# A two-layer graph kernel on one core: the first half of batch 0's adjacency product no longer asks for the whole adjacency, and its head is put in a new order

## The chip, the core and the metric

The kernel runs on one core of one Trainium2 chip. The metric is the device time of one execution in microseconds (us). The kernel before was timed three times: median 1860.45 us, lowest 1859.78, highest 1862.21.

## The reference, cut to what matters

```python
x: (16, 1024, 512) float32      adj: (1024, 1024) of 0.0 and 1.0, 3% ones
# layer 0
h   = relu(layernorm(x))
hw  = h @ W
e   = leaky_relu(s1[:, :, None] + s2[:, None, :]) * adj      # s1, s2 = hw @ a1, hw @ a2
att = softmax(e, axis=2)
x   = x + elu(att @ hw + beta * hw)
# layer 1
h   = relu(layernorm(x))
y   = adj @ h
x   = x + (y @ weight + bias)
```

The kernel computes each product from two float16 parts per factor, hi + lo, so that it keeps float32 accuracy: three products (hi·hi, hi·lo, lo·hi) stand for one. In `y = adj @ h` the low part of adj is zero when adj is exact in float16, as it is here; the kernel finds that out on the chip and skips the product with the low part.

## The kernel before, in words

**Tiles.** N = 1024 rows of a batch are eight tiles of 128 rows (T = 8); the 512 channels are four blocks of 128 (K = 4). TH = 4 is half of the tiles, and a "half" is 512 rows.

**Stages.** Each batch goes through these groups of matmuls on TensorE (PE), eight of each: `ATT`, `GW`, `Y`, `OUT`. For the first two batches ("weights first") `ATT` holds h @ W, one tile of 12 matmuls each, on h tiles turned by DMA transposes (`TURN_H0`), and `GW` holds att @ hw, 24 matmuls each, on attention rows turned by `TURN`. For later batches `ATT` is att @ h (24 matmuls each) and `GW` multiplies by W (12 each). `Y` is adj @ h: for each half of the rows, four blocks of channels, 16 matmuls each (8 with h's hi part, 8 with its lo part). `OUT` is y @ weight, 12 each. Every group of four writes the four PSUM banks `sums`, and a group may start on a bank when the group before has been emptied from it (`bank_free`, `emptied`).

**Order.** Nothing in the program is dynamic. Each operation has a due time in a table (`Times`, lines 54 to 298), in slots, 1121 to a batch. A program run ahead of time made these tables. Each engine's code walks through the slots and emits what is due; so the tables fix only the order of the instructions on each engine and in SP's DMA queue, and semaphores set the real times. The rows after the first one of a table are due times from the start of the kernel, for batches 0 to 3: the head. The first row is the repeating order of the loop over the batches 4 to 15. For TensorE, what is due in a slot is emitted matmul groups first (`group`), then `start`, then `step`; an earlier slot stands ahead of a later one.

**The adjacency.** In the head the kernel turns adj once and keeps it: `adjT_hi` and `adjT_lo`. Tile n of adj is loaded to a stage (`LOAD_STAGE`, SP, L594), its absolute sums are taken (`SUM_ADJ`, ScalarE, L735), from the sums of four tiles come power-of-two scales (`SCALE_ADJ`, VectorE, L902 to L906), then its hi part (`ADJ_HI`, ScalarE, L739), its lo part (`ADJ_LO`, VectorE, L912), the sum of the lo part's absolute values (`SUM_LOW`, ScalarE, L743), and two DMA transposes (`TURN_ADJ`, SP, L598). The stages are four places inside `h1_hi` and `h1_lo`, tile n in place n % 4, so h1 of batch 0 must not be written before all eight low sums are taken (L797's wait at H1_HI 0 and L691's at H1_LO 0, `low_summed` >= 8). The hi and lo rows lie in yT_hi and yT_lo, four tiles at a time; tile n + 4 waits there for tile n's transposes.

**The low-part answer.** `MOST_LOW` (VectorE, L916) takes the largest of the eight low sums in each partition, `PEAK_LOW` (TensorE, L1024) spreads it through `s2_rows[0]`, `INEXACT` (VectorE, L854 and L919) makes 0 or 1 of it. Ahead of Y of batch 0 TensorE calls `adj_low` (L1034 to L1042): it waits for all eight tiles of adj to be turned and for the answer, and loads it to a register. Each block of Y then branches on that register around the eight matmuls with `adjT_lo`.

**Y of batch 0, first half.** It is split: the "early" part is 32 matmuls (four blocks, the tiles 0 to 3 of h, hi and lo) and needs only four tiles of h1; the rest, 8 matmuls per block, needs all eight.

```python
if b.first and n == 0:
    adj_low()
early = (b.first or b.last) and half == 0
if early and n == 0:
    pe.wait_ge(h1_lo_ready, b.count(T, TH))
    for d_early in range(K):
        bank_free("y", b, half, d_early)
        y_terms(d_early, half, range(TH), start=True)
```

Names in the trace: PT is the buffer of turned tiles, `h_hi` and `h_lo` stand for h0_hi, h1_hi and their lo parts; in a row "out<-in" of a matmul the moving operand stands first.

Of the kernel before, what the change touches and what calls it, by code (L numbers as in the profile page):

```python
# [31 lines left out]
class Times:  # L32
# [9 lines left out]
    def of(self, b):  # L42
# [3 lines left out]
        if isinstance(b.number, int) and b.number >= BATCHES - 2:  # L46
# [14 lines left out]
STATS0 = Times([27, 38, 45, 57, 118, 209, 311, 334],  # L61
# [4 lines left out]
RSTD0 = Times([140, 419],  # L66
              [102, 262],
              [413, 949],
              [1359, 1694],
              [2391, 2760])  # L70
SHIFT0 = Times([81, 383],
               [118, 281],
               [448, 970],
               [1374, 1706],
               [2426, 2778])
RELU0 = Times([66, 91, 262, 334, 411, 485, 528, 582],
# [4 lines left out]
H0_HI = Times([126, 276, 370, 410, 508, 559, 564, 675],  # L81
# [4 lines left out]
H0_LO = Times([310, 312, 368, 448, 465, 491, 562, 792],  # L86
# [4 lines left out]
DOTS = Times([96, 124, 244, 372, 452, 462, 480, 486],  # L91
# [64 lines left out]
             at_end=([], [0, 3, 27, 61]))  # L156
RECIP = Times([1543],
              [792],
              [1919],
              [2857],  # L160
              at_end=([], [22]))
# [1046 lines left out]
```

## Time and profile before

| what | value |
|---|---|
| median of 3 runs | 1860.45 us (1859.78 to 1862.21) |
| the profiled execution, its time | 1864.37 us |
| its span in the profile | 1862.5 us |
| granted TensorE clock, mean over the span | 0.995 |
| TensorE matmul (PE) busy | 1797.4 us, 97% |
| VectorE (DVE) busy | 1451.8 us, 78% |
| ScalarE (ACT) busy | 1048.5 us, 56% |
| GpSimd (POOL) busy | 791.2 us, 42% |
| DMA engines | 52.8% of 16 engines' span by queue q1 |

The span is that of the profiled execution; 1.9 us lie around it in its own time, and that time stands 3.9 us over the median. PE's busy time is modelled from its pipelined matmuls, so the place of its idle time says more than its sum. SP issues all DMAs in one queue, in order; a row "SPq" is one issue, and its duration is the time the queue took for it.

### The profile page before, as it was taken

To read this page: it belongs to the slowest core of one execution; us is meant where nothing else is said; L and a number is where in the kernel's file an instruction comes from. 1 tells how busy PE (TensorE), PEld (TensorE's weight loads), DVE (VectorE), ACT (ScalarE), POOL (GpSimd) and SP (SyncE) were. 2 spreads that over 40 slices of the span, in tenths; PEclk is the share of its full clock that TensorE was granted. 3 is DMA by queue.
4 is the path that set the end of the run, shared out by engine and by line. 5 is a ranking of instruction groups with operands and counts; after the bars stand their busy time and mean duration, and the time that the engine had idled before them with its cause. 6 is when DMAs were issued, how large, how long until landed. Compare 5 with 4: busy or idle time off the path is not lost.

```text
span 1862.5 us, 26217 instructions
## 1 busy us (share of the span) xinstructions
PE 1797.4 (97%) x8331; PEld 820.0 (44%) x8331; DVE 1451.8 (78%) x2461; ACT 1048.5 (56%) x1600; POOL 791.2 (42%) x648
## 2 busy tenths in 40 slices
PE   3877999999999999999999999999999999999999
PEld 1333444444444444444444444444444444444444
DVE  7988988887877878887887878877887787877342
ACT  5877665656646456564655646456564556646231
POOL 2255244543536435253443535435253443536141
PEclk9998999999999999999999999999999999999999
DMA  6987944646454572654646364462654546454301
GB/s 203 218 172 171 223 127 115 158 97 167 111 137 134 127 181 59 163 148 107 160 110 158 109 142 131 124 181 59 160 152 106 161 97 166 112 141 122 78 23 46
DMA packets 379635, 249.33 MB, mean 134 GB/s; under 512 B 313040, under 2 KB 313040, under 8 KB 379472
## 3 DMA queue, kind: packets, MB, share of 16 engines
q1 hardware_dynamic: 379472, 247.27, 52.8%
q8 instruction: 88, 1.44, 0.3%
q14 instruction: 75, 0.61, 0.1%
HBM read 138.15 MB, written 33.55 MB: 92 GB/s over the span
## 4 chain that ended last, share of the span: by engine, by line
PE 83%; DVE 5%; issue 3%; ACT 2%; POOL 2%; SPq 2%; DMA 1%; DVEq 0%; POOLq 0%; ACTq 0%
PE sums L1054 60%; PE sums L1060 11%; PE sums L1066 11%; DVE stats_of L1006 1%; SPq L621 1%; POOL h_lo L691 1%; SPq L598 1%; PE s_rows L1024 1%; POOL x L684 1%; DVE elu L935 1%; POOL x L697 0%; DVE gT_lo L930 0%; DVE shift L878 0%; DVE probs L974 0%; DVE rows_lo L953 0%
## 5 line engine op out<-in xcount | busy, mean ns | idle before, releaser
L1054 PE MATMUL sums<-PT,h_hi 128*128 128x512 f16 x1792 | 533.0, 379 | 0.2
L1054 PE MATMUL sums<-PT,h_lo 128*128 128x512 f16 x896 | 339.6, 379 | 0.0
L703 POOL TENSOR_TENSOR h_lo<-h,h_hi 128x512 f16<-128x512 f32 x128 | 169.2, 1322 | 395.7 <-ACT h_hi L812 395.6
L684 POOL TENSOR_TENSOR x<-x,elu 128x512 f32<-128x512 f32 x124 | 164.6, 1331 | 364.5 <-DVE elu L937 190.6
L1054 PEld LDWEIGHTS sums<-PT,h_hi 128*128 128x128 f16 x1792 | 174.8, 98 | 212.7 <-issue 2.0
L1060 PE MATMUL sums<-adjT_hi,h_hi 128*128 128x512 f16 x1024 | 244.1, 380 | 13.3 <-POOL h_lo L691 10.9
L1066 PE MATMUL sums<-adjT_hi,h_lo 128*128 128x512 f16 x1024 | 243.9, 380 | 0.0
L691 POOL TENSOR_TENSOR h_lo<-h,h_hi 128x512 f16<-128x512 f32 x128 | 165.5, 1296 | 119.0 <-ACT h_hi L797 119.0
L1054 PE MATMUL sums<-w_hi,yT_hi 128*128 128x512 f16 x512 | 194.0, 379 | 0.0
L1054 PE MATMUL sums<-w_lo,yT_hi 128*128 128x512 f16 x512 | 194.0, 379 | 0.0
L1054 PE MATMUL sums<-w_hi,yT_lo 128*128 128x512 f16 x512 | 194.0, 379 | 0.0
L953 DVE SCALAR_TENSOR_TENSOR rows_lo<-probs,scale,rows_hi 128x1024 f16<-128x1024 f32 x120 | 160.2, 1335 | 32.9 <-ACT rows_hi L772 25.9
L801 ACT ACTIVATE h<-x,shift,rstd 128x512 f32<-128x512 f32 x124 | 100.0, 807 | 137.2 <-DVE shift L878 117.2
L759 ACT ACTIVATE elu<-sums,z_rows 128x512 f32<-128x512 f32 x128 | 87.4, 684 | 149.8 <-PE sums L1054 146.1
L1054 PE MATMUL sums<-w_hi,gT_hi 128*128 128x512 f16 x448 | 169.8, 379 | 1.7 <-DVE gT_lo L930 1.7
L697 POOL TENSOR_TENSOR x<-x,bias_rows 128x512 f32<-128x512 f32 x124 | 170.1, 1383 | 0.0
L1054 PE MATMUL sums<-w_hi,gT_lo 128*128 128x512 f16 x448 | 169.8, 379 | 0.0
L1054 PE MATMUL sums<-w_lo,gT_hi 128*128 128x512 f16 x448 | 169.8, 379 | 0.0
L974 DVE SCALAR_TENSOR_TENSOR probs<-s_rows,s,probs 128x1024 f32<-128x1024 f32 x120 | 153.4, 1278 | 14.1 <-ACT probs L788 12.7
L817 ACT ACTIVATE h<-x_in,shift,rstd 128x512 f32<-128x512 f32 x120 | 95.7, 807 | 121.0 <-DVE s L999 61.8
L1060 PEld LDWEIGHTS sums<-adjT_hi,h_hi 128*128 128x128 f16 x1024 | 99.9, 98 | 131.9 <-POOL h_lo L691 11.6
L1066 PEld LDWEIGHTS sums<-adjT_hi,h_lo 128*128 128x128 f16 x1024 | 100.4, 98 | 121.4 <-issue 1.1
(131 smaller groups left out, 2908.2 us busy)
## 6 DMA issues: line engine op xcount, KB each, us to landing
adj_in<-in_adj_dram SPq DMA_DIRECT2D x128, 512.0 KB, 4.1
x<-in_x_dram SPq DMA_DIRECT2D x124, 256.0 KB, 3.2
out_dram<-x SPq DMA_DIRECT2D x124, 256.0 KB, 2.5
x_in<-in_x_dram SPq DMA_DIRECT2D x120, 256.0 KB, 3.6
h_hi<-in_adj_dram SPq DMA_DIRECT2D x4, 512.0 KB, 4.9
PT<-rows_hi SPq DMA_TRANSPOSE x128, 3.5
PT<-rows_lo SPq DMA_TRANSPOSE x128, 3.3
h_lo<-in_adj_dram SPq DMA_DIRECT2D x4, 512.0 KB, 5.7
```

What stands on the lines that cost most here:

```text
L684: pool.tensor_tensor(x1_of(b, n), x1_of(b, n), elu[:, n % 2, :], ALU.add).then_inc(x1_ready, 1)
L691: pool.tensor_tensor(h1_lo[:, n, :], h1[:, n % 2, :], h1_hi[:, n, :], ALU.subtract)\
L697: pool.tensor_tensor(x1_of(b, n), x1_of(b, n), bias_rows[:, :], ALU.add).then_inc(x1_bias_ready, 1)
L703: pool.tensor_tensor(h0_lo[:, b.parity, n, :], h0_of(b, n), h0_hi[:, b.parity, n, :], ALU.subtract)\
L759: act.activation(elu[:, n % 2, :], sums[n % 4][:, :], ACT.Exp, scale=z_rows[:, b.parity, n:n + 1])\
L801: act.activation(h1[:, n % 2, :], x1_of(b, n), ACT.Relu, bias=shift1[:, n:n + 1], scale=rstd1[:, n:n + 1]).then_inc(h1_ready, 1)
L817: act.activation(h0_of(b, n), x1[:, n, :] if b.first else x_in[:, n % 4, :], ACT.Relu, bias=shift0[:, n:n + 1], scale=rstd0[:, n:n + 1]).t ...
L953: dve.scalar_tensor_tensor(rows_lo[:, n % 2, :], probs_of(b, n), p_scale, rows_hi[:, n % 2, :], ALU.mult, ALU.subtract).then_inc(rows_lo_r ...
L974: dve.scalar_tensor_tensor(own, s2_rows[b.parity][:, :], s1[:, b.parity, n:n + 1], own, ALU.add, ALU.max)\
L1054: last = pe.matmul(bank, stationary, moving, start=(j == 0), stop=(j == len(pairs) - 1))
L1060: pe.matmul(sums[d][:, :], h1_hi[:, j, cols], adjT_hi[:, j, rows], start=(start and j == tiles[0]), stop=False)
L1066: last = pe.matmul(sums[d][:, :], h1_lo[:, j, cols], adjT_hi[:, j, rows], start=False, stop=(stop and j == tiles[-1]))
```

## The change

The steady rows of all tables (the loop's order) and the tail's rows are the same. Every row of the head is new, and with it the order on all five queues. Around the adjacency:

- Y of batch 0 waits, for each half of its rows, only for the four tiles of adj that belong to the half; the load of the answer (now one per half, in two registers) stands behind the early part for the first half.
- `MOST_LOW`, `PEAK_LOW` and `INEXACT` are done twice, once for four low sums each.
- The tiles 4 to 7 of adj go through two places (1, 3, 1, 3) in place of four, and their scales come in two groups of two. h1_hi 0 to 3 and h1_lo 0 to 3 of batch 0 may then be written when three low sums are taken; the tiles 4 to 7 of h1 wait for all eight.
- yT_hi of batch 0 waits for the transposes of tiles 4 to 7.
- The first spread of batch 2 (`SPREAD` 0 of batch 2, on TensorE) shares `s2_rows[0]` with the answers; it waits for both answers in place of one.

```diff
@@ tables, number of due time in slots; only what the text speaks of @@
-LOAD_X   batch 0 [0, 4, 20, 41, 50, 58, 62, 66],   batch 1 [70, 75, 180, 313, 545, 634, 716, 771]
+LOAD_X   batch 0 [27, 55, 73, 82, 96, 105, 151, 160], batch 1 [188, 216, 225, 286, 662, 671, 819, 854]
-LOAD_X   batch 2 [1119, 1175, 1230, 1259, 1395, 1489, 1571, 1575]
+LOAD_X   batch 2 [1162, 1192, 1266, 1301, 1495, 1499, 1556, 1594]
-DOTS     batch 2 [1430, 1482, 1511, ...]
+DOTS     batch 2 [1430, 1519, 1588, ...]
-SPREAD   batch 2 [1569, 1571, 1669, 1697, ...]
+SPREAD   batch 2 [1471, 1707, 1736, 1816, ...]
-Y        batch 0 [1431, 1448, 1465, 1483, 1500, 1534, 1573, 1608]
+Y        batch 0 [1474, 1491, 1508, 1526, 1543, 1578, 1612, 1647]
-ATT      batch 1 [..., 1253, 1279],  batch 2 [2279, ...]
+ATT      batch 1 [..., 1327, 1358],  batch 2 [2320, ...]
-TURN     batch 2 [2074, 2100, 2180, 2211, ...]
+TURN     batch 2 [2115, 2149, 2224, 2258, ...]
-LOAD_A = [12]
+LOAD_A = [0]
-LOAD_W = [8, 24, 28, 45]
+LOAD_W = [18, 36, 46, 64]
-LOAD_BIAS = [210]
+LOAD_BIAS = [769]
-W_LO = [205, 466]
+W_LO = [270, 551]
-LOAD_STAGE = [54, 353, 597, 642, 975, 1004, 1033, 1038]
+LOAD_STAGE = [197, 295, 464, 625, 1018, 1067, 1173, 1196]
-SUM_ADJ = [201, 401, 655, 825, 1045, 1062, 1093, 1110]
+SUM_ADJ = [321, 376, 701, 728, 1083, 1107, 1219, 1237]
-SCALE_ADJ = [869, 1124]
+SCALE_ADJ = [752, 1121, 1251]
-TURN_ADJ = [950, 979, 1008, 1042, 1205, 1234, 1268, 1293]
+TURN_ADJ = [967, 1037, 1086, 1111, 1331, 1364, 1423, 1448]
-SUM_LOW = [955, 972, 998, 1021, 1175, 1193, 1205, 1217]
+SUM_LOW = [897, 972, 1029, 1053, 1159, 1178, 1298, 1326]
-MOST_LOW = [1308]
+MOST_LOW = [1083, 1369]
-PEAK_LOW = [1311]
+PEAK_LOW = [1199, 1384]
-INEXACT = [1325]
+INEXACT = [1259, 1449]
-TURN_H0 batch 1 [811, 837, 889, 1067, 1093, 1123, 1149, 1179]
+TURN_H0 batch 1 [863, 889, 915, 1136, 1214, 1240, 1275, 1305]
@@ memory and semaphores @@
+        adj_stage = adj_places + [adj_places[k] for k in (1, 3, 1, 3)]
+        adj_stage_before = {4: 1, 5: 3, 6: 4, 7: 5}
+        adj_groups = [range(0, 4), range(4, 6), range(6, 8)]
-        adj_turned = [sem(f"adj_turned{k}") for k in range(4)]
+        adj_turned = [sem(f"adj_turned{k}") for k in range(T)]
@@ SP @@
                     if n >= 4:
-                        sp.wait_ge(low_summed, n + 1 - 4)
+                        sp.wait_ge(low_summed, adj_stage_before[n] + 1)
@@ GpSimd, H1_LO, and the same on ScalarE, H1_HI @@
-                    if b.first and n == 0:
-                        pool.wait_ge(low_summed, T)
+                    if b.first and n in (0, TH):
+                        pool.wait_ge(low_summed, T if n else 3)
@@ VectorE @@
-                for _ in tiles_at(MOST_LOW, time):
-                    dve.wait_ge(low_summed, T)
-                    dve.tensor_reduce(peak[:, 2:3], low_sums[:, :], AX.X, ALU.max).then_inc(peak_ready, 1)
+                for half in tiles_at(MOST_LOW, time):
+                    dve.wait_ge(low_summed, TH * half + TH)
+                    dve.tensor_reduce(peak[:, 2 + half:3 + half], low_sums[:, TH * half:TH * half + TH], AX.X, ALU.max)\
+                        .then_inc(peak_ready, 1)
@@ TensorE @@
-            def adj_low():
-                if low:
-                    return
-                pe.wait_ge(w_split, 2)
-                for turned in adj_turned:
-                    pe.wait_ge(turned, 64)
-                pe.wait_ge(inexact_ready, 1)
-                low.append(pe.value_load(inexact[0:1, 0:1], min_val=0, max_val=1))
+            def adj_low(half):
+                pe.wait_ge(inexact_ready, half + 1)
+                low.append(pe.value_load(inexact[0:1, half:half + 1], min_val=0, max_val=1))
@@ TensorE, Y @@
-                    if b.first and n == 0:
-                        adj_low()
+                    if b.first and d == 0:
+                        pe.wait_ge(w_split, 2)
+                        for turned in adj_turned[TH * half:TH * half + TH]:
+                            pe.wait_ge(turned, 32)
                     early = (b.first or b.last) and half == 0
                     if early and n == 0:
...
                             y_terms(d_early, half, range(TH), start=True)
+                    if b.first and d == 0:
+                        adj_low(half)
@@ TensorE, SPREAD @@
                         if isinstance(b.number, int) and b.number == 2:
-                            pe.wait_ge(inexact_ready, 1)
+                            pe.wait_ge(inexact_ready, 2)
@@ TensorE, PEAK_LOW @@
-                    pe.wait_ge(peak_ready, 1)
+                    pe.wait_ge(peak_ready, half + 1)
                     pe.wait_ge(leaky_ready, T)
-                    spread(s2_rows[0], 0, peak[:, 2:3]).then_inc(low_spread, 1)
+                    at_least(pe, inexact_ready, half)
+                    spread(s2_rows[0], half, peak[:, 2 + half:3 + half]).then_inc(low_spread, 1)
```

## Rows read from the trace of the kernel before

**Rows 1.** Windows: stretch, its length, then busy us of PE, PEld, DVE, ACT, POOL; clock, DMA share, GB/s.
```profile
0.00:154.00 154.00, 96.60 (x412) 42.21 (x413) 131.19 (x270) 114.10 (x171) 61.09 (x57) 0.94 0.86 199
154.00:500.00 346.00, 346.00 (x1608) 158.23 (x1608) 288.22 (x483) 208.63 (x318) 148.83 (x121) 1.00 0.59 146
```

**Rows 2.** Timeline of TensorE around the start of Y of batch 0.
```profile
142.92 0.32 PE L1024 MATMUL s_rows<-ident,peak 128*128 128x128 f32 x1
...
153.92 1.86 PE L1060 MATMUL sums<-adjT_hi,h_hi 128*128 128x512 f16 x4 [10.67 <-POOL h_lo L691]
```

**Rows 3.** Line 1042, the load of the answer: durations in ns, then start times.
```profile
L1042 PEldq TENSOR_LOAD <-inexact x1: 489/489/489, 152.9 to 152.9; - x1
```

**Rows 4.** Timeline of SP's queue: the last transpose of adj, tile 7, lo part.
```profile
149.86 1.31 SPq L598 DMA_TRANSPOSE adjT_lo<-yT_lo  x1
```

**Rows 5.** The chain that ended last, in order of time: start, us, what.
```profile
153.92 1.86 PE sums L1060 x4
...
162.51 0.86 PE sums L1060 x4
...
169.42 1.73 PE sums L1060 x8
```

**Rows 6.** Line 1062, the branch on the answer, in Y of batch 0.
```profile
L1062 PEldq COMPARE_BRANCH  x8: 202/212/344, 159.3 to 177.7; - x8
```

**Rows 7.** Timeline of SP's queue: first attention transpose, last transpose of h0 of batch 1.
```profile
57.41 1.23 SPq L621 DMA_TRANSPOSE PT<-rows_hi  x1
...
134.94 1.26 SPq L630 DMA_TRANSPOSE PT<-h_lo  x1
```

**Rows 8.** Windows: before the first transpose, SP's full stretch, and what is left to Y.
```profile
0.00:20.00 20.00, 1.32 (x7) 1.35 (x8) 8.88 (x26) 4.66 (x4) 2.25 (x9) 1.00 0.80 288
...
57.40:136.20 78.80, 65.37 (x285) 28.24 (x284) 72.64 (x132) 62.96 (x97) 28.63 (x22) 0.94 0.96 200
136.20:154.00 17.80, 5.98 (x27) 2.59 (x28) 14.25 (x27) 17.57 (x29) 16.16 (x14) 0.80 1.00 204
```

**Rows 9.** Timeline of DVE, first column sum, first of the dots, last h_lo before Y.
```profile
8.11 0.69 DVE L888 CUSTOM_DVE_ANT_0 junk<-h_hi,elu 128x512 f16<-128x512 f32 x1 [3.55 <-DMA elu<-in_L_gnn_a_dram]
...
24.86 0.68 DVE L996 CUSTOM_DVE_ANT_0 junk<-h,v_rows 128x512 f16<-128x512 f32 x1
...
146.32 0.66 DVE L927 SCALAR_TENSOR_TENSOR h_lo<-sums,h_hi 128x512 f16<-128x512 f32 x1
```

**Rows 10.** Tile adj_in, its DMAs from 130 to 160 us: issue to landing, shortest, median, longest.
```profile
DMA to landing us min/median/max: 3.1/4.6/5.7
```

**Rows 11.** Timeline of DVE: one LEAKY, one MASK, and the answer's first instruction.
```profile
138.93 1.28 DVE L974 SCALAR_TENSOR_TENSOR probs<-s_rows,s,probs 128x1024 f32<-128x1024 f32 x1
...
140.37 1.21 DVE L980 CUSTOM_DVE_ANT_0 probs<-probs,adj_in 128x1024 f32<-128x1024 f32 x1
...
144.26 0.26 DVE L854 TENSOR_REDUCE peaks<-s_rows 128x1 f32<-128x128 f32 x1
```

**Rows 12.** Timeline of DVE and, last, of POOL, where one meets the other.
```profile
87.94 2.20 DVE L953 SCALAR_TENSOR_TENSOR rows_lo<-gT_hi,scale,rows_hi 128x1024 f16<-128x1024 f32 x1 [0.23 <-ACT rows_hi L772]
...
95.55 1.27 DVE L953 SCALAR_TENSOR_TENSOR rows_lo<-gT_lo,scale,rows_hi 128x1024 f16<-128x1024 f32 x1
...
87.79 1.27 POOL L684 TENSOR_TENSOR x<-x,elu 128x512 f32<-128x512 f32 x1 [3.29 <-DVE elu L937]
```

**Rows 13.** Timeline of DVE: the five instructions of SCALE_ADJ, first and last.
```profile
93.47 0.16 DVE L902 TENSOR_SCALAR adj_sums<-adj_sums 128x4 f32<-128x4 f32 x1
...
94.16 0.22 DVE L906 TENSOR_SCALAR o_scales<-adj_pow,scale 128x4 f32<-128x4 f32 x1
```

**Rows 14.** Timeline of SP's queue: the last of the four turned rows that ATT of batch 2 needs.
```profile
242.87 1.33 SPq L621 DMA_TRANSPOSE PT<-rows_lo  x1
```

**Rows 15.** Timeline of TensorE: last matmul of GW of batch 1, first of ATT of batch 2.
```profile
245.89 0.38 PE L1054 MATMUL sums<-h_hi,PT 128*128 128x512 f16 x1
246.27 0.59 PE L1054 MATMUL sums<-PT,h_hi 128*128 128x512 f16 x2
```

More of the change, by code:

```diff
@@ L56 @@
 LOAD_X = Times([2, 21, 122, 136, 138, 197, 247, 288],
[4 rows of a table removed]
[4 rows of a table added]
 STATS0 = Times([27, 38, 45, 57, 118, 209, 311, 334],
[4 rows of a table removed]
[4 rows of a table added]
 RSTD0 = Times([140, 419],
[L67 to L70, printed above, removed]
+              [134, 233],
+              [437, 967],
+              [1372, 1721],
+              [2319, 2723])
 SHIFT0 = Times([81, 383],
[L72 to L75, printed above, removed]
+               [150, 293],
+               [455, 998],
+               [1385, 1745],
+               [2402, 2732])
@@ L289 @@
-TURN_ADJ = [950, 979, 1008, 1042, 1205, 1234, 1268, 1293]
-SUM_LOW = [955, 972, 998, 1021, 1175, 1193, 1205, 1217]
-MOST_LOW = [1308]
-PEAK_LOW = [1311]
-INEXACT = [1325]
-TURN_H0 = [[153, 184, 241, 283, 327, 398, 443, 473],
-           [811, 837, 889, 1067, 1093, 1123, 1149, 1179]]
+LOAD_A = [0]
+LOAD_BETA = [92]
+LOAD_W = [18, 36, 46, 64]
+LOAD_W2 = [114]
+LOAD_BIAS = [769]
+COLUMNS = [47, 66, 75, 93, 101, 126, 143, 152]
+COLUMNS_SPREAD = [160]
+ROWS = [198]
+BETA_IDENT = [211]
+BETA_SCALES = [159]
@@ L351, in live, with run @@
         return {s: Batch(pair, r - s) for s in range(STAGES)}
-    def run(eng, iteration, before_loop=None):
+    def run(eng, iteration):
         def edge(r):
@@ L492, in two_layers @@
         w_summed = sem("w_summed")
-        stage_loaded = [sem(f"stage_loaded{k}") for k in range(4)]
+        stage_loaded = [sem(f"stage_loaded{k}") for k in range(T)]
         adj_summed = sem("adj_summed")
@@ L763, in step @@
                     act.wait_ge(y_done, b.count(T, n + 1))
+                    if b.first and n == 0:
+                        for turned in adj_turned[TH:]:
+                            act.wait_ge(turned, 32)
                     act.activation(yT_hi[:, d, half * HALF:(half + 1) * HALF], sums[d][:, :], ACT.Copy,
@@ L793, in step @@
                     act.wait_ge(h1_ready, b.count(T, n + 1))
-                    if b.first and n == 0:
-                        act.wait_ge(low_summed, T)
+                    if b.first and n in (0, TH):
+                        act.wait_ge(low_summed, T if n else 3)
                     act.activation(h1_hi[:, n, :], h1[:, n % 2, :], ACT.Copy).then_inc(h1_hi_ready, 1)
@@ L898, in start @@
                                              hi[:, :, :].rearrange("p k c -> p (k c)"), ALU.mult, ALU.subtract).then_inc(w_split, 1)
-                for group in tiles_at(SCALE_ADJ, time):
-                    tiles, before = slice(4 * group, 4 * group + 4), 5 * group
-                    dve.wait_ge(adj_summed, 4 * group + 4)
+                for k in tiles_at(SCALE_ADJ, time):
+                    tiles, before = slice(adj_groups[k].start, adj_groups[k].stop), 5 * k
+                    dve.wait_ge(adj_summed, adj_groups[k].stop)
                     dve.tensor_scalar(adj_sums[:, tiles], adj_sums[:, tiles], TINY, None, ALU.max).then_inc(adj_scaled, 1)
@@ L1061, in y_terms @@
                 if stop:
-                    with pe.If(low[0] > 0):
+                    with pe.If(low[half] > 0):
                         for j in range(T):
@@ L1118, in group @@
                     half, d = divmod(n, K)
-                    if b.first and n == 0:
-                        adj_low()
+                    if b.first and d == 0:
+                        pe.wait_ge(w_split, 2)
+                        for turned in adj_turned[TH * half:TH * half + TH]:
+                            pe.wait_ge(turned, 32)
                     early = (b.first or b.last) and half == 0
@@ L1166, in start @@
                     last.then_inc(v_spread, 1)
-                for _ in tiles_at(PEAK_LOW, time):
-                    pe.wait_ge(peak_ready, 1)
+                for half in tiles_at(PEAK_LOW, time):
+                    pe.wait_ge(peak_ready, half + 1)
                     pe.wait_ge(leaky_ready, T)
-                    spread(s2_rows[0], 0, peak[:, 2:3]).then_inc(low_spread, 1)
+                    at_least(pe, inexact_ready, half)
+                    spread(s2_rows[0], half, peak[:, 2 + half:3 + half]).then_inc(low_spread, 1)
             def iteration(batches):
@@ L1179, in iteration @@
                         step(batches[stage], SLOTS * stage + slot)
-            run(pe, iteration, adj_low)
+            run(pe, iteration)
 _INS = ["x", "adj", "L0_gnn_W", "L0_gnn_a", "L0_gnn_beta", "L1_gnn_weight", "L1_gnn_bias"]
```

126 lines of the change are left out of this document (60 added, 66 removed), and 180 rows, old and new, of tables (ADD_X, ATT, DIAGONAL, DOTS).

## The prediction, made before the changed kernel ran

> **What bounds the kernel now.** I read the table of windows first. After 154 us TensorE has no idle time for 346 us, before it 57.4 of 154 us are idle [rows 1]. So the span is the time at which Y of batch 0 starts, plus matmuls that the change leaves as they are, plus a tail that it doesn't touch. A microsecond by which Y starts earlier is a microsecond of the span, as long as everything that feeds TensorE behind it can follow.
>
> What holds Y? TensorE idles from the spread of the answer at 142.9 to 153.92, and the row names POOL's h_lo [rows 2]. The code says otherwise: the early part needs four tiles of h1_lo, not the eighth. Line 1042, the load of the answer, starts at 152.9 and matmuls follow at 153.92, so all semaphores were there at 152.9, and the load costs 1.0 us [rows 3]. The last transpose of adj was issued at 149.86 and took the queue until 151.17 [rows 4]; it is what landed last. Y of batch 0 waits for tiles 4 to 7 of adj, though its first half doesn't read them. That wait is what the change removes.
>
> **The chain behind the start.** From 153.92 the early part takes until 162.51, the rest of the first half until 169.42 [rows 5]. The early part is 32 matmuls; two blocks' worth later run at 0.216 us each (0.86 for four), so 6.9 us would do: 1.7 us go to the first eight, which run at half the rate. The engine had idled 10.7 us before.
>
> **Step 1, the wait for tiles 4 to 7 goes (a gain), and what is late next.** I looked in TensorE's new order for what stands ahead of Y. There is the first spread of batch 2: due at 1471, Y at 1474, and the early part is emitted in Y's slot, so behind the spread. In the order before, that spread was due at 1569, behind Y's sixth block. The spread needs the first dots of batch 2 (VectorE, due 1430) and, by its changed wait, both answers (VectorE, due 1449). So even the first half of Y now waits for the answer on tiles 4 to 7, only through another instruction. The next late thing is therefore the second answer on VectorE; I call its time G. Y's early part starts 0.2 us behind G.
>
> **Step 2, the load of the answer (nothing).** It costs 1.0 us in front of an idle array [rows 3]. Now both loads stand behind matmuls. The branch ahead of the lo part of Y's first block runs at 159.3 [rows 6], while the matmuls behind it start at 163.4 (after the four hi ones from 162.51 [rows 5]): the sequencer is some 4 us ahead of the array. That covers the load, if its semaphores are set. For the first half they are; for the second, tiles 4 to 7 must be turned some 15 us after G, by an order that puts their last transposes before G. If the cover is gone, each load costs up to 1.0 us; bounds 0 to 2.0, I take 0, since the row with the branch is the nearest.
>
> **Step 3, G by SP's queue.** SP issues without a gap worth naming from 57.41 to 136.2 [rows 7]: 20 pairs of transposes and 17 loads. The same stretch after, up to the last transpose of h0 of batch 1, holds the same 20 pairs, one tile of adj less (it is loaded earlier) and three small loads more, so 19 loads. Two more issues add 0.9 us to 78.8. Its start is the first attention tile, on VectorE; VectorE had 11.1 of its first 20 us idle [rows 8], since the x tiles stood ahead of a and W. With these first its column sums, which began at 8.11 [rows 9], begin some 3 us earlier and no longer stop for the fourth W tile; up to the first attention tile its list is as long as before (the second W_LO moved behind it, one MASK and one h_lo before it). Not all of it arrives; I take 1.4 us, SP's stretch from 56.0 to 135.7. Behind that: the pair of adj tile 4 (2.5), the issue of an adj tile (0.5), its landing 4.6 [rows 10], MASK 1.2, LEAKY 1.2 [rows 11], the dots 1.5 (two instructions of 0.7 [rows 9]), the diagonal 0.3 and the answer 0.4: 12.1 us. G is 147.8.
>
> **Step 4, G by VectorE's work.** VectorE finished the last h_lo of batch 1 at 146.9 [rows 9]. Up to the second answer its new list holds beyond that one MASK, two LEAKYs, one pair of dots, one more SCALE_ADJ (0.9 us [rows 13]), one more largest sum and one more answer: 6.5 us, 153.4. Against that it regains 4.8 of the 11.1 us at the start, and of the 9.7 idle us between 57.4 and 154 [rows 8] between none and 3, those in which it waited for the late tiles of adj. G is 145.6 to 148.6. The two routes meet; I take 148.0, and since they take turns in holding each other, 145.5 to 151 as its bounds.
>
> These sums use durations without interference. The same rows_lo instruction took 2.20 us while POOL added x and 1.27 us else [rows 12]. The Trainium skill (SBUF — State Buffer, section "Who interferes with whom") says that GpSimd and VectorE share a port pair as an exclusive lock, and the loser fully blocks; by that rule alone each of the 36 POOL operations between 57.4 and 154 could cost VectorE a microsecond. The row shows one that did. As the before kernel had the same meetings, its 9.7 us outside busy time and its stretched instructions already carry them, and I add nothing.
>
> **Step 5, from G to the second half of Y.** Start 148.2; early part 8.6 as before (ATT of batch 1 ends some 6 us ahead, so the array is idle first, as it was, and I keep the 1.7 us of slow matmuls); h1_lo's eighth tile is due within 1 us of G, so it is there at 156.8; the rest of the first half 6.9. The second half starts at 163.7 against 169.42 [rows 5]: 5.7 us earlier. Tiles 4 to 7 of adj have their last transposes due at G's time, so they land by 153.
>
> **Step 6, what comes after.** The order behind Y is as before up to a few places. One of them has no room: ATT of batch 2 needs four turned tiles. SP's issue of the last took until 244.2 [rows 14], and ATT starts at 246.27, 0.16 us behind the last GW matmul's place [rows 15]. The first of these four waits in SP's queue for GW's fourth tile on TensorE, so this race is run anew wherever GW stands. In the new order SP has eight loads between and around the four pairs where it had four, four times 0.45 us of issue, but fewer right ahead of them. Bounds: nothing (the two cancel) to 3 us (four transfers of 256 KB more at the rows' rate, plus the wait for the last rows_lo); I take 0.7, near the lower end, since the loads have only changed sides.
>
> **Step 7, priced at nothing.** The third SCALE_ADJ, second MOST_LOW and PEAK_LOW are in step 4. Two stage places in place of four make tiles 6 and 7 wait for low sums 5 and 6; what hides it is that SP's queue is full anyway. If that cover goes, see the second rival. The wait of yT_hi for tiles 4 to 7 comes after 160 us, when they are long turned. The loop and the tail are unchanged.
>
> **Sum.** 5.7 - 0.7 = 5.0 us off. The profiled execution, 1864.37, would be 1859.4; it stands 3.9 us over the median, so against 1860.45 the forecast is **1855.4 us**. G's bounds and the other terms give this case 1852 to 1860.
>
> **Rivals.**
> 1. *Y starts with the due times.* If VectorE keeps them, the second answer comes at 144 to 145 (1452 slots of 0.099 us, by Y's 35 slots for 16 matmuls of 3.46 us [rows 5], and a little for the start), and nothing else is late: 8 to 9 us off, 1852 or a little less. For it: VectorE's regained start. Against: no head before was as fast as its due times (Y's second half was due at 1500, 149 us, and came at 169.42). A chance of 0.1.
> 2. *Slower: the two places.* The load of adj tile 6 stands in SP's queue and waits for low sum 5, with the transposes of tiles 4 to 7 of h0 of batch 1 behind it. From there to the second answer it is 27.8 us (158 slots, 15.7, of queue up to the end of the last transpose, 12.1 behind it). G reaches 153.7, where all gain is gone, when that low sum ends at 125.9. Due it is at 116. The chain to it, landing of tile 5, sum, scales, hi, lo, low sum, is 11 us on engines that are over 80% busy [rows 8]. Each further microsecond is one on the span: at 131 the time is 1865. A chance of 0.12 for slower.
> 3. *The gain is given back at ATT of batch 2 or behind it.* VectorE is 83% busy from 154 to 500 [rows 1]; if the last rows_lo or the loads make ATT late by 3 to 5 us, the time is 1858.5 to 1861. For it: there was no slack [rows 14, 15]. A chance of 0.23.
> 4. The forecast: 0.55.
>
> **Range.** 80%: 1851.0 to 1861.0. About 0.2%, 3.7 us, is what a measurement can tell. The forecast's case lies mostly beyond it (G up to 149.5), rival 1 wholly: faster 0.57. The rest of the forecast's case and most of rival 3: same 0.31. Slower 0.12.
>
> **What would show it.** Right: TensorE's first spread of batch 2 just ahead of the first L1060-like matmul at 147 to 149; slow matmuls at first; no gap at Y's second half; idle time before 154 us down by 5 to 6 us. Wrong: matmuls of Y before the spread of batch 2 (step 1); SP waiting at a stage load for ScalarE (rival 2); a gap at ATT of batch 2 (rival 3); a gap of 1 us where the answer is loaded (step 2).

## The result, and the profile after

The changed kernel is slower: median 1870.07 us of six runs (1867.97 to 1872.20), beside 1860.27 for the kernel before. The ratio of the runs is 1.0048, with a 95% interval of 1.0038 to 1.0058. That is 8.9 us more (the two medians are 9.8 apart), against a forecast of 5.0 us less. The profiled execution took 1868.69 us, its span is 1866.9 at a mean clock of 0.993.

Windows of the kernel after, the two stretches of [rows 1]:

```profile
0.00:154.00 154.00, 97.83 (x414) 43.01 (x415) 137.16 (x282) 112.19 (x170) 58.84 (x56) 0.94 0.81 197
154.00:500.00 346.00, 341.12 (x1575) 155.60 (x1574) 284.11 (x467) 205.79 (x314) 145.31 (x122) 0.99 0.58 143
```

Up to 154 us TensorE does hardly more than before (97.8 us for 96.6), though VectorE does 6 us more. And the stretch that had no idle time now has 4.9 us of it. Two places answer for this. The first is the start of Y; timeline of TensorE, then the chain that ended last, answering to [rows 2] and [rows 5]:

```profile
145.17 0.32 PE L1033 MATMUL s_rows<-ident,peak 128*128 128x128 f32 x1
153.32 0.45 PE L1033 MATMUL s_rows<-ident,s 128*128 128x128 f32 x1 [7.83 <-DVE inexact L927]
```
```profile
153.76 1.75 PE sums L1064 x4
...
162.25 0.86 PE sums L1064 x4
...
169.16 1.73 PE sums L1064 x8
```

The spread of batch 2 stands ahead of Y and waits for the second answer. It runs at 153.32, and Y's second half starts at 169.16, 0.26 us earlier than in [rows 5]. No idle time stands at either load of the answer.

The second place is the attention matmuls of batch 2, which in [rows 15] followed without a gap. Timeline of TensorE, then of SP's queue, which issues the last two of the four tiles they need (see [rows 14]):

```profile
250.78 1.01 PE L1058 MATMUL sums<-PT,h_hi 128*128 128x512 f16 x2 [4.88 <-DVE elu L946]
...
273.95 1.89 PE L1064 MATMUL sums<-adjT_hi,h_hi 128*128 128x512 f16 x8
```
```profile
240.64 1.80 SPq L623 DMA_TRANSPOSE PT<-rows_hi  x1
242.49 3.51 SPq L623 DMA_TRANSPOSE PT<-rows_lo  x1
246.11 1.24 SPq L623 DMA_TRANSPOSE PT<-rows_hi  x1
247.39 1.33 SPq L623 DMA_TRANSPOSE PT<-rows_lo  x1
```

The releaser named, VectorE's elu, is not the one. The elu instruction that ended just before them (250.72) empties the bank of the matmul group of tile 6. The first attention group needs the bank of tile 4, and that elu had ended at 245.89. What these matmuls also need is four turned tiles. The last was issued until 248.72 and landed at 250.53, 0.25 us ahead of them; in all the kernels below that wait here, and in the kernel before, the same 0.24 to 0.25 us lie between this landing and the first attention matmul. The second row of TensorE's timeline is Y of batch 1. From 250.78 to there it is 23.17 us, where the kernel before takes 20.71 (246.27 to 266.98). Granted clock of that stretch in the kernel after (stretch, length, PE busy with its count, clock, DMA share, GB/s):

```profile
226.00:246.00 20.00, 19.90 (x93) 1.00 1.07 251
250.80:262.00 11.20, 11.20 (x41) 0.78 0.01 1
262.00:273.90 11.90, 11.90 (x57) 1.00 0.25 88
```

After 4.88 us of idle time the engine runs part of 11 us at the lower of its two levels (1.2 in place of 2.4 GHz): 41 matmuls where 52 fit at the full clock (see e7). So Y of batch 1 stands at 273.95 in place of 266.98, 7.0 us later: 0.3 us less at Y, 4.9 of waiting, 2.5 of slow matmuls. The spans of the two profiled executions differ by 4.4 us only; the one before lost 0.6 us of TensorE in each of four stretches of 200 us of the loop, the one after in one. The ratio of all runs says 8.9. What lies between 7.0 and 8.9 isn't settled.

### The profile page after: what moved, and what is told of

The parts are those of the page before. It is cut to its first block, busy times and chain, and to the rows that moved or that the text cites. A ratio compares the mean times of both kernels' runs of the same rounds, so it can differ in the third digit from the quotient of the medians.

```text
span 1866.9 us, 26238 instructions
## 1 busy us (share of the span) xinstructions
PE 1800.0 (96%) x8332; PEld 821.8 (44%) x8332; DVE 1459.8 (78%) x2469; ACT 1047.3 (56%) x1600; POOL 787.2 (42%) x648
## 4 chain that ended last, share of the span: by engine, by line
PE 88%; DVE 7%; ACT 1%; issue 1%; DMA 1%; POOL 1%; SPq 0%; DVEq 0%; POOLq 0%; ACTq 0%
PE sums L1058 64%; PE sums L1064 12%; PE sums L1070 12%; PE s_rows L1033 1%; DVE stats_of L1015 1%; DVE elu L944 1%; DMA adj_in<-in_adj_dram 1%; DVE elu L946 1%; DVE rows_lo L962 1%; DVE junk L1008 1%; DVE stats_of L994 0%; DVE junk L1005 0%; POOL h_lo L694 0%; DMA PT<-rows_lo 0%; DVE yT_lo L919 0%
## 5 line engine op out<-in xcount | busy, mean ns | idle before, releaser
L694 POOL TENSOR_TENSOR h_lo<-h,h_hi 128x512 f16<-128x512 f32 x128 | 167.5, 1311 | 126.0 <-ACT h_hi L804 125.9
L983 DVE SCALAR_TENSOR_TENSOR probs<-s_rows,s,probs 128x1024 f32<-128x1024 f32 x120 | 153.6, 1280 | 14.3 <-ACT probs L795 12.9
L779 ACT ACTIVATE rows_hi<-probs,scale 128x1024 f16<-128x1024 f32 x120 | 136.8, 1140 | 36.2 <-DVE probs L970 34.6
L989 DVE CUSTOM_DVE_ANT_0 probs<-probs,adj_in 128x1024 f32<-128x1024 f32 x120 | 149.8, 1248 | 8.0 <-DMA adj_in<-in_adj_dram 3.8
```

The costliest lines, as they stand in the source:

```text
L694: pool.tensor_tensor(h1_lo[:, n, :], h1[:, n % 2, :], h1_hi[:, n, :], ALU.subtract)\
L779: act.activation(rows_hi[:, n % 2, :], probs_of(b, n), ACT.Copy, scale=p_scale)\
L983: dve.scalar_tensor_tensor(own, s2_rows[b.parity][:, :], s1[:, b.parity, n:n + 1], own, ALU.add, ALU.max)\
L989: dve.tensor_tensor_reduce(own, own, adj_in[:, n % 2, :], 1.0, -HUGE, ALU.mult, ALU.max, top[:, n:n + 1])\
```

## The experiments

All ratios are to runs of the kernel before on the same chip, with 95% intervals; 0.001 is 1.9 us. "After" is the changed kernel; e1 and so on are variants of it or of the kernel before, described below. "Y, 2nd part" is the start of the 8 matmuls per block that need all of h1, "ATT 2" that of batch 2's attention matmuls, "Y 1" that of Y of batch 1; the last two have TensorE's wait ahead of them in brackets. Where no wait stands ahead of Y's second part, its start is that of the chain. All times are of the profiled execution, in us.

| kernel | Y, 2nd part | ATT 2 | Y 1 | ratio |
|---|---|---|---|---|
| before | 162.51 | 246.27 (0) | 266.98 (0) | 1 |
| after | 162.25 | 250.78 (4.88) | 273.95 (0) | 1.0048 (1.0038 to 1.0058) |
| e1 | 155.04 | 244.94 (4.28) | 267.34 (0) | 1.0008 (0.9999 to 1.0017) |
| e6 | 161.64 | 248.78 (3.49) | 271.18 (0) | 1.0026 (1.0015 to 1.0037) |
| e4 | 167.99 | 257.01 (5.27) | 279.86 (0) | 1.0078 (1.0064 to 1.0092) |
| e3 | - | 249.68 (1.35) | 276.67 (6.11) | 1.0063 (1.0049 to 1.0076) |
| e13 | 155.94 | 243.86 (2.44) | 270.81 (4.39) | 1.0030 (1.0019 to 1.0041) |
| e5 | 156.51 | 241.38 (0.95) | 267.24 (4.98) | 1.0019 (1.0010 to 1.0027) |
| e7 | 156.24 | 242.39 (2.23) | 265.23 (1.96) | 0.9992 (0.9984 to 1.0001) |
| e2 | 153.58 | 244.04 (1.04) | 264.76 (0) | 0.9990 (0.9981 to 0.9999) |
| e2b | 152.94 | 241.70 (1.17) | 262.42 (0) | 0.9988 (0.9979 to 0.9997) |
| e2c | 152.43 | 240.34 (1.86) | 262.07 (0.85) | 0.9993 (0.9984 to 1.0002) |
| e2d | 153.98 | 241.33 (0.17) | 262.96 (0.74) | 0.9982 (0.9973 to 0.9992) |
| e9 | 164.15 | 247.74 (0) | 268.46 (0) | 1.0006 (0.9997 to 1.0014) |

e1, e5, e7 and e13 are the same kernel up to Y and show 155.04 to 156.51. "After" and e3 are the same kernel up to Y too, and in them the spread of batch 2 ran at 153.32 and at 155.15. So single executions scatter by up to 1.8 us there, and less than that is read from ratios alone.

**e1: the spread late.** The kernel after with one due time changed.

```diff
-SPREAD   batch 2 [1471, 1707, ...]
+SPREAD   batch 2 [1580, 1707, ...]
```


> The kernel after with one due time changed: the first spread of batch 2, which waits for both answers, stands behind the second block of Y's second half (1580) in place of ahead of Y (1471). Theory A (the spread's wait for the second answer held Y): the early part starts when its banks are free, 146.3 to 148.8 us in place of 153.8; the second part at 155.5 to 156.5 in place of 162.25 (h1_lo of eight tiles ends at 155.5), the second half of Y at 163 to 164.5 in place of 169.16. Theory B (something else ended last too): Y stays within 1 us of 153.8. For the whole time: if the stall ahead of batch 2's attention matmuls (4.9 us in the kernel after) only grows by what Y gains, 1868 to 1870; if those tiles follow, 1864 to 1866. I expect A and a total of 1867 to 1870.

One changed number takes 7.4 us off (1.0048 to 1.0008). Timeline of TensorE in e1:

```profile
145.33 1.02 PE L1064 MATMUL sums<-adjT_hi,h_hi 128*128 128x512 f16 x4 [0.36 <-DVE h_lo L936]
...
155.04 1.04 PE L1064 MATMUL sums<-adjT_hi,h_hi 128*128 128x512 f16 x4 [2.64 <-POOL h_lo L694]
...
244.94 1.01 PE L1058 MATMUL sums<-PT,h_hi 128*128 128x512 f16 x2 [4.28 <-DVE elu L946]
```

Y starts when its banks are free, 8.4 us earlier. In this execution the matmuls behind the wait of 2.64 us ran slowly (clock 0.85 from 155.0 to 166.2), so the second half of Y starts 5.4 us earlier, at 163.6. What I had not expected: the wait ahead of the attention matmuls did not grow. They come 5.8 us earlier, with a wait of 4.3 us ahead of them, nearly as long as before.

**e6: the answer sooner.** The kernel after, spread still early, with two entries of VectorE's order moved.

```diff
-DOTS     batch 2 [1430, ...]
+DOTS     batch 2 [1402, ...]
-INEXACT = [1259, 1449]
+INEXACT = [1259, 1403]
```


> The kernel after, its spread of batch 2 still ahead of Y, with two entries of VectorE's order moved forward: the dots of batch 2's tile 0 (1402 in place of 1430) and the second answer (1403 in place of 1449), both now ahead of the mask of tile 1 of batch 1 and what follows it. Theory A (the second answer was late by its place in VectorE's order: its peak was spread at 145.5, but VectorE came to it at 152.7): VectorE takes the dots at 148.7, the answer is there at 150.5, Y's early part starts at 151 in place of 153.8, and the time falls by 2 to 3 us below the kernel after's. Theory B (the work is only swapped, so that what Y gains is lost behind it): the time is within 1 us of the kernel after's, a ratio of 1.0043 to 1.0053 to the kernel before. I expect A, a ratio of 1.0032 to 1.004.

The spread ran at 151.72 in place of 153.32, later than the 150.8 or so expected, and the ratio still fell by 0.0022, 4 us (1.0015 to 1.0037 beside 1.0038 to 1.0058: the two intervals just don't meet). Where the 4 us lie can't be read from the two profiled executions: they differ by 1.6 us at the spread, less than two equal kernels do, and by 1.4 us in the wait ahead of ATT 2. Theory A holds in kind. The second answer was late because of where it stood on VectorE, as the timeline of VectorE in the kernel after shows:

```profile
144.96 0.15 DVE L923 TENSOR_REDUCE peak<-low_sums 128x1 f32<-128x4 f32 x1
...
148.61 1.21 DVE L989 CUSTOM_DVE_ANT_0 probs<-probs,adj_in 128x1024 f32<-128x1024 f32 x1
...
151.09 0.68 DVE L1005 CUSTOM_DVE_ANT_0 junk<-h,v_rows 128x512 f16<-128x512 f32 x1
...
152.70 0.28 DVE L861 TENSOR_REDUCE peaks<-s_rows 128x1 f32<-128x128 f32 x1
153.02 0.15 DVE L927 TENSOR_SCALAR inexact<-peaks 128x1 int32<-128x1 f32 x1
```

The largest low sums were there at 145.1 and spread by 145.5; VectorE came to them 7.2 us later, behind four h_lo, a shift, a mask, a LEAKY and the dots.

**e4: the order without the half wait.** e1, with both halves waiting for all eight tiles.

```diff
-                        for turned in adj_turned[TH * half:TH * half + TH]:
+                        for turned in adj_turned:
```


> The kernel with the spread late (e1) in which both halves of Y wait for all eight transposed tiles again: what is left of the change is its order, its two places and its two answers, without the wait that the change halves. The last transposes stand in SP's queue at 156 to 157, so the early part cannot start before 158 to 159 us, in place of 145.3 in e1. Theory A (the half wait is worth what the late tiles cost in this order): the second part at 165 to 166 in place of 155.0, the second half of Y at 173 to 175, and the time 7 to 11 us above e1's, 1870 to 1874. Theory B (VectorE's own work sets the head behind Y, so most of Y's delay is absorbed): under 5 us above e1. I expect A, at its lower end, some 8 us.

```profile
159.54 1.86 PE L1064 MATMUL sums<-adjT_hi,h_hi 128*128 128x512 f16 x4 [13.24 <-DMA adjT_lo<-yT_lo]
```

That is TensorE's timeline in e4: here the releaser is the right one. It is 13.0 us slower than e1, more than I expected, and the slowest of all. So the new order without the half wait, with its two places and two answers (which no run takes apart from the order), costs 14.5 us. In the profiled execution some 5.6 of it lie at Y's start (159.54 for 153.92), since the last transpose of adj is issued until 157.65, not until 151.17 [rows 4]. The attention matmuls follow at 257.01, with 5.27 us of waiting ahead of them and 2.1 of slow matmuls in them. The half wait pays for all of that and doesn't beat it (e1).

**e3 and e13: five loads moved behind the turned tiles**, in the kernel after and in e1.

```diff
-LOAD_X   batch 3 [1998, 2019, 2141, 2213, ...]
+LOAD_X   batch 3 [1998, 2019, 2259, 2262, ...]
-RELOAD_X batch 1 [..., 2184, 2209]
+RELOAD_X batch 1 [..., 2260, 2261]
-LOAD_ADJ batch 2 [..., 2205, 2472, 2590]
+LOAD_ADJ batch 2 [..., 2259, 2472, 2590]
```


> The kernel after with five loads (x of batch 3 tiles 2 and 3, the reloads of x of batch 1 tiles 6 and 7, adj tile 5 for batch 2) moved in SP's queue from between the transposes of batch 2's tiles 0 to 3 to behind them. Theory A (the stall is made in SP's queue: 5.3 us for tile 2's pair of transposes, behind loads): the last transposed tile lands 2 to 3 us earlier, the stall ahead of the attention matmuls of batch 2 falls from 4.9 us to 2 to 3 us, and the time by 2 to 3 us. Theory B (VectorE makes the rows late, rows_lo of tile 3 ready at 243.7 against 238.9 before): the landing moves by under 1 us. The time then stays within 1 us of the kernel after's. In both the rest of VectorE's lateness leaves at least 2 us of stall. I expect A, 1866 to 1868.5.

> The kernel after with both edits, the spread of batch 2 behind the second half's second block of Y and the five loads behind batch 2's four transposed tiles. If the rows of batch 2 set the start of its attention matmuls, the total equals that of the loads' edit alone within 1 us, however early Y starts, and the stall is longer by Y's gain. If Y's earlier start also brings the rows of batch 2 forward, the total falls by a further 3 to 5 us, to 1861 to 1864. I expect 1865 to 1868, so no version of the new order that beats the kernel before.

The wait ahead of ATT 2 fell from 4.88 to 1.35 and from 4.28 to 2.44. The loads made part of it. From the last low row on VectorE that the four tiles need to the first attention matmul it was 7.0 us in the kernel after (243.74 to 250.78) and 7.2 in e1, and it is 5.0 and 5.2 us in e3 and e13: some 2 us. The time rose by 2.8 and 4.1 us all the same (for e3 the interval overlaps that of the kernel after, for e13 it is clear of e1's): TensorE now waits 6.1 and 4.4 us ahead of Y of batch 1, which neither expectation had named.

**e5 and e7: which load, and whom it holds.** e5 is e1 with LOAD_X and LOAD_ADJ moved as above and the reloads left. e7 is e5 with

```diff
-STATS0   batch 3 [2096, 2234, 2278, 2287, ...]
+STATS0   batch 3 [2096, 2234, 2381, 2382, ...]
-RSTD0    batch 3 [2319, 2723]
+RSTD0    batch 3 [2395, 2723]
```


> The kernel with the spread late (e1) and, behind the transposes of batch 2's tiles 0 to 3, only three loads (x of batch 3 tiles 2 and 3, adj tile 5 for batch 2); the reloads of x of batch 1 keep their place. In the run with both edits Y of batch 1 then waited 4.4 us for h1_lo. Theory A (that wait came from the reloads of x, moved late): it is gone here, the stall ahead of batch 2's attention is 2.4 to 3.5 us in place of 4.3, and the time 1 to 2 us under e1's. Theory B (h1_lo waits for something else): the wait of 3 to 5 us stays and the time is 3 us or more over e1's. I expect A.

> The kernel with the late spread and the three loads behind the turned tiles (e5), and in VectorE's order the statistics of batch 3's tiles 2 and 3 behind those of batch 1's tiles 4 to 7 (with GpSimd's rstd of batch 3 behind that of batch 1). In e5 VectorE waited 4.0 us for x of batch 3 there, and TensorE 5.0 us for h1_lo ahead of Y of batch 1. Theory A (that wait of VectorE's made TensorE's): it is gone, TensorE's wait ahead of Y of batch 1 falls under 1 us, and the time is 4 to 5 us under e5's, at or up to 2 us under the kernel before. Theory B (VectorE's work is the bound there and the wait only shows where): TensorE still waits 2 to 4 us, 1 to 2 us under e5. I expect A, a ratio of 0.999 to 1.

e5 missed: the reloads were not it, and the wait of 5.0 us stayed. VectorE's timeline in e5:

```profile
243.95 0.69 DVE L1015 BATCH_NORM_STATS2 stats_of<-x_in 128x6 f32<-128x512 f32 x1 [4.04 <-DMA x_in<-in_x_dram]
```

In VectorE's order the statistics of batch 3 stand ahead of those of batch 1's tiles 4 to 7, on which h1 and Y of batch 1 hang. The load of tile 2 of batch 3 is issued at 240.0, where in e1 it was issued at 226.4 and read at 240.9. So a load for two batches later, moved too far, stopped VectorE for 4 us. e7 puts the statistics behind, and the ratio falls from 1.0019 to 0.9992, 5 us, as expected. With it the loss of the kernel after is undone step by step: 1.0048 there, 1.0008 with the spread late (e1), 0.9992 with loads and statistics moved too (e7). TensorE's wait did not go under 1 us (1.96); the rest of it may be VectorE's work, which no run tests. Timeline of TensorE in e7, and the clock in its attention matmuls:

```profile
242.39 0.59 PE L1058 MATMUL sums<-PT,h_hi 128*128 128x512 f16 x2 [2.23 <-DMA PT<-rows_lo]
...
265.23 1.89 PE L1064 MATMUL sums<-adjT_hi,h_hi 128*128 128x512 f16 x8 [1.96 <-POOL h_lo L694]
```
```profile
242.40:253.60 11.20, 11.20 (x52) 1.00 0.22 83
```

e1 and e7 wait for equally long in sum (4.28; 2.23 and 1.96), but after the two shorter waits the clock stayed up. That is worth 1.5 us: these matmuls took 22.4 us in e1, 20.9 in e7 (22.8 less its second wait).

**e2: the half wait in the old order.** The kernel before, with the one part of the change that the document's title names. Its edit also lets ScalarE's first yT_hi of batch 0 wait for all transposes; those lines are left out here.

```diff
-                for turned in adj_turned:
-                    pe.wait_ge(turned, 64)
                 pe.wait_ge(inexact_ready, 1)
...
-                    if b.first and n == 0:
-                        adj_low()
+                    if b.first and d == 0:
+                        pe.wait_ge(w_split, 2)
+                        for turned in adj_turned:
+                            pe.wait_ge(turned, 64 if half else 32)
...
+                    if b.first and n == 0:
+                        adj_low()
                     if not early:
```


> The kernel before with one thing of the change alone: the first half of Y waits for the first transposes of each pair of tiles (tiles 0 to 3), and the one answer is loaded behind the early part; four stage places, one answer and the old head order stay. yT_hi 0 of batch 0 waits for all transposes. Theory A (the waits are sound, the new order spoilt them): the early part starts at 144 to 147 us in place of 153.9 (h1_lo of four tiles ends at 143.7, the last bank is emptied at 147.0), the second part at 154 to 155.5 in place of 162.5 (h1_lo of eight tiles ends at 153.8), the second half of Y some 7 us earlier, near 162. Theory B (what is won at Y is given back where the attention matmuls of batch 2 wait for their last turned tile, which in the kernel before landed at 246.1, when TensorE came at 246.3): they still start at 245 to 247 and the time is the same within 2 us, 1858 to 1861. Theory C (the batch 2 tiles follow TensorE earlier): the time falls by 4 to 7 us, to 1853 to 1856. I hold A and, of the others, B.

Timeline of TensorE in e2:

```profile
143.75 1.02 PE L1060 MATMUL sums<-adjT_hi,h_hi 128*128 128x512 f16 x4 [0.73 <-POOL h_lo L691]
...
153.58 1.04 PE L1060 MATMUL sums<-adjT_hi,h_hi 128*128 128x512 f16 x4 [2.77 <-POOL h_lo L691]
...
163.14 1.89 PE L1060 MATMUL sums<-adjT_hi,h_hi 128*128 128x512 f16 x8 [0.79 <-DVE yT_lo L945]
...
169.44 1.90 PE L1060 MATMUL sums<-adjT_hi,h_hi 128*128 128x512 f16 x8 [2.68 <-DVE yT_lo L945]
...
244.04 0.59 PE L1054 MATMUL sums<-PT,h_hi 128*128 128x512 f16 x2 [1.04 <-DMA PT<-rows_lo]
```

Y's second part comes 8.9 us earlier, the attention matmuls 2.2, and the time falls by 1.9 us. Faster, if by little (the interval ends at 0.9999), and four fifths of the gain are lost. On the way to the attention matmuls 3.5 us go to VectorE's low parts of y, 1.7 to slow matmuls behind the wait of 2.77 us (clock 0.85 from 153.6 to 164.8) and 1.0 to the turned tiles.

**e2b, e2c, e2d and e9: what takes it.** The first three are each e2 with

```diff
-YT_LO    batch 0 [1476, 1526, 1541, 1547, ...]
+YT_LO    batch 0 [1448, 1477, 1497, 1499, ...]
```

and e2c also with STATS1 2 and 3 of batch 1 at 2198 and 2199 (2155 and 2179), e2d also with LOAD_ADJ 2 of batch 1 at 1265 (1318). e9 is the kernel before with that load alone.

> The half wait alone, with the first four low parts of y (YT_LO 0 to 3 of batch 0) put further ahead in VectorE's order (1448, 1477, 1497, 1499 in place of 1476, 1526, 1541, 1547). In the half wait alone TensorE waited 0.8 and 2.7 us for them, at 163 and 169. Theory A (their place in VectorE's order is the reason): both waits are gone or under 0.5 us in sum, the second half of Y ends 3 us earlier. If the rows of batch 2 set the start of its attention matmuls (VectorE was busy for 93% of 154 to 244), the gain is lost there, its stall grows from 1.0 to 3 or 4 us and the time stays within 1 us of the half wait alone, 1858 to 1861; if not, 1856 to 1857.5. I expect the first.

> As the run before, and two statistics of batch 1 (STATS1 2 and 3) moved behind the last low rows of batch 2's first half in VectorE's order, 1.8 us of VectorE's work. If VectorE's work ahead of those rows sets the landing of the last transposed tile, it lands 1.5 to 2 us earlier than in the run before and the time falls by as much, to 2 us under it; if SP's queue or the statistics' own followers (the shift, h1 of batch 1, and Y of batch 1) bound it, no change within 0.7 us, or a new wait ahead of Y of batch 1. I expect 1 to 2 us less.

> The kernel before with the half wait, the low parts of y sooner, and one load moved forward in SP's queue: tile 2 of adj for batch 1's mask, from behind the last transposes of adj to ahead of those of tile 6 (1265 in place of 1318), which Y no longer needs at its start. VectorE waited 3.1 us for that load at 151.3. Theory A (from Y to the attention matmuls of batch 2 VectorE's work is the bound): the wait is gone, all that follows on VectorE is 2.5 to 3 us earlier, those matmuls start 2 to 3 us earlier and the time falls by 1.5 to 3 us below that of the half wait with the low parts of y sooner, a ratio of 0.9973 to 0.998. Theory B (VectorE's idle time there was slack that it takes elsewhere): the ratio stays at 0.9985 to 0.9995. I expect A.

> The control: the kernel before with that one load moved forward and nothing else. Here Y still waits for all transposes of adj, which now come 0.5 us later. Theory A (VectorE's 3.2 us of waiting is worth time whatever Y does): 1 to 2 us faster. Theory B (only where Y starts early does VectorE's work matter): within 0.7 us of the kernel before, or 0.5 us slower. I expect B.

e2b: both waits in Y are gone, the attention matmuls come 2.3 us earlier, and the ratio (0.9988) can't be told from e2's. (Up to 1.7 of the 2.3 us need not be the edit's: in this execution the matmuls behind a wait as long as e2's, 2.78 us, ran at the full clock.) e2c: 1.4 us earlier again, but with a new wait of 0.85 us ahead of Y of batch 1, ratio 0.9993; inconclusive, and not the gain I expected. e2d is the fastest kernel of the study: 0.9982, median 1858.58 beside 1862.54, 3.4 us under the kernel before and 12 under the kernel after. Its interval overlaps those of e2 and e2b, and its attention matmuls come 0.4 us earlier than e2b's, not 2 to 3. In e9 the same load brings nothing, or costs 1 us (the interval holds both): it puts two pairs of transposes back, the last ends at 151.88 for 151.17, and Y, which still waits for them, starts 0.7 us later. VectorE between Y and ATT 2 (154 to 244 us), first in the kernel before, then in e2b:

```profile
154.00:244.00 90.00, 90.00 (x415) 41.04 (x415) 79.87 (x135) 56.17 (x87) 29.17 (x23) 0.98 0.84 204
```
```profile
154.00:244.00 90.00, 86.22 (x399) 38.72 (x398) 84.54 (x140) 57.61 (x88) 32.79 (x25) 1.00 0.82 204
```

VectorE is at 94% of that stretch in e2b, 89% in the kernel before; TensorE now has 3.8 us of idle time in it. Once Y starts early, VectorE is probably the bound. That is an argument from busy shares; only e2d took something off VectorE, a wait, and its gain over e2b is within the intervals.

## Why the prediction was wrong

**Step 1 was right.** The spread ahead of Y carries the wait for the second answer; e1 shows that its place alone costs 7.4 us. I had read it, and then taken it for harmless because I believed the answer would come at 148.

**Steps 3 and 4, the time G: 148.0 forecast, 153.2 measured.** Both routes failed, and that they met was no evidence. Step 3's last part came out, but by luck: the last transpose of h0 ended at 141.13, and 12.0 us later the answer was there, for 12.1 (the terms add up to 12.2). I had counted a path through the landing of an adj tile; VectorE was busy for 11.7 of these 12.0 us and came to the mask without waiting for any load. And the stretch before it began at 58.14, not 56.0, and took 83.0 us, not 79.7. SP's waits in it, in the kernel after (us in total, times, longest):

```profile
SPq L339 <- DVE rows_lo L962: 11.5, 5, 3.9
SPq L596 <- ACT h_lo L746: 2.3, 2, 1.4
SPq L339 <- POOL h_lo L706: 2.1, 1, 2.1
SPq L339 <- PE sums L1058: 1.8, 1, 1.8
SPq L596 <- ACT h_hi L746: 1.4, 1, 1.4
SPq L642 <- DVE top L989: 0.8, 1, 0.8
```

That is 19.9 us in all; in the kernel before SP waited 1.7 us there. The queue's own time even fell: the 40 transposes took it 54.0 us, where in the kernel before they took 64.1. "SP issues without a gap" was true of a queue that the old order kept full; the new one made it wait, most of all for VectorE's rows. So step 4 decided. VectorE's busy time, before up to its last h_lo, after up to the answer (windows of VectorE alone: busy, count, clock, DMA share, GB/s):

```profile
0.00:146.98 146.98, 126.94 (x265) 0.96 0.85 199
```
```profile
0.00:153.17 153.17, 137.16 (x282) 0.94 0.81 196
```

It had 10.2 us more to do where I had summed 6.5, and idled 4.0 us less (20.0 to 16.0) where I had it regain 5.4. Those are the 5.2 us. Of the 3.7 that the sum lacks, some 2.6 are instructions of VectorE that were stretched while GpSimd worked, to which I had added nothing. Over these two stretches nine exceed the median of their form by more than 0.3 us, by 7.4 us in all, and in the kernel before five, by 4.8 (medians up to 154 us; another choice of them moves this by a microsecond). One of the nine is the shift of batch 2's first half, 1.11 us, which I had left off the list. The rest I can't name. The Trainium skill (SBUF — State Buffer, "Who interferes with whom") makes of the port pair an exclusive lock. I had read that as up to a microsecond for each of GpSimd's operations, which is more than the section says: it exempts VectorE instructions with at most one input in SBUF, outside their two-port modes. The trace shows 56 operations of GpSimd up to 154 us and nine stretched instructions, by 0.4 to 1.0 us each. It bears out the rule's sign, not my size.

**Step 2 and the slow matmuls of step 5 were right;** step 5's start was G's.

**Step 6 is the larger failure: 0.7 us taken, 3 us as its bound, 7.3 measured** (4.88 of waiting, 2.46 of slow matmuls). I named the place, and that this race is run anew wherever GW stands. That held, and is why an unchanged Y didn't spare the kernel: with Y's start at 145.3, 153.8 and 159.5 (e1, after, e4) the attention matmuls come at 244.9, 250.8 and 257.0, each behind 4.3 to 5.3 us of waiting. What failed is the size that I gave it. The wait belongs to the order between Y and the rows. e3, e13, e5 and e7 show one part of it: loads issued between the turned tiles. From the last low row to the first attention matmul it is 7.0 and 7.2 us with them there (after, e1), 4.7 to 5.2 without them. The other part is those rows themselves. From the start of Y's second half to the last of them it is 69.7 us in the kernel before, and 74.7, 74.1 and 73.8 in after, e1 and e4 (in e2, which has the old order but an early Y, 74.3). What in VectorE's new order makes this longer when Y is late stays open. I had counted those loads, saw that they had "only changed sides", and took the lower end. And I had priced the wait, but not the clock that falls behind it. Together the answer's lateness (Y's second half at 169.16 for 163.7, 5.5 us) and this step (6.6 us over its 0.7) make 12.1 of the 13.9 us between -5.0 and 8.9; the rest is what isn't settled above.

**The rivals.** Rival 3 named the place, with 0.23; the wait lay within its 3 to 5 us, but the slow matmuls came on top, and it did not reckon with a late Y. Rival 2 came near its point: low sum 5 ended at 124.5 against 125.9, and SP waited 1.4 us at the load of tile 6, on a queue that waited for VectorE longer than for that. Rival 1 did not happen. What none held is that the rest of the change, above all its order, costs 14.5 us of its own (e4): I took the order as given and priced only the places where it had no room.

## What to carry over

When a wait is relaxed and the order of everything changes with it, price the order apart: the wait alone in the old order (e2) was faster, the new order without it (e4) was the slowest of all. In a static order, look for what stands ahead of the instruction that you free, on its engine and on the one that feeds it; one moved due time was worth 7.4 us (e1), two others 4 us (e6). And a load can only move as far as the first instruction that stands behind its reader on an in-order engine: follow that engine's list, not the load's own need.

## What was not expected of the hardware

The clock made a wait cost more than its length, but not always. After TensorE had idled 0.95, 1.04, 1.17, 1.35 and 2.23 us (e5, e2, e2b, e3, e7), the attention matmuls of batch 2 took 20.7 to 20.9 us, as after no wait at all (20.7); after 2.44, 3.49, 4.28, 4.88 and 5.27 us (e13, e6, e1, after, e4) they took 22.6, 22.4, 22.4, 23.2 and 22.9. The same idle time in two pieces (e7) cost only itself. At Y's second part the length of the wait didn't decide: over the 11.2 us behind a wait of 2.50, 2.64 and 2.77 us (e13, e1, e2) the granted clock was 0.86, 0.85 and 0.85, but behind 2.50, 2.51, 2.78 and 2.79 us (e5, e7, e2b, e2c) it was 1.00. So executions of kernels that are equal up to there (e1 and e5) differ by 1.7 us in the same 32 matmuls.

Where a landing DMA ended the wait ahead of ATT 2, the profile named VectorE's elu in the kernel after and in e1, and the DMA itself elsewhere (e2, e7). In those two an elu ended close ahead of the matmuls (250.72 for 250.78, 244.69 for 244.94), but it belongs to a later tile, whose bank the first matmuls don't use. What told them apart was the landing, at 250.53 and 244.70: the 0.24 us behind it are the same in every kernel that waits there.
